# Later transposes of the exchanged activations in the first sequence of a fused eight-core macaron block

**Profiler page.** One profiled execution on the slowest core, in us unless ns is written; L12 is line 12 of the kernel. 1 busy time (PEld: TensorE's weight loads), 2 busy tenths in 40 slices (PEclk: granted clock), 3 DMA queues, 4 the chain that ended last, 5 costly groups with the idle time before them and its releaser, 6 DMA issues.

```text
span 4512.5 us, 69153 instructions; the slowest of 8 cores (4487.7 to 4512.5 us)
## 1 busy us (share of the span) xinstructions
PE 4433.5 (98%) x20535; PEld 2028.3 (45%) x20952; DVE 3224.0 (71%) x5581; ACT 1244.5 (28%) x2103; POOL 91.2 (2%) x144
## 2 busy tenths in 40 slices
PE   8999999999999999999999999999999999999999
PEld 3444444444444444444444444444444444444444
DVE  3656657777778776777777877677777787677766
ACT  2011133222222214322222220532222222242222
POOL 2000000000000000000000000000000000000000
PEclk9999999999999999999999999999999999999999
DMA  9767564576765536457676555465657554554654
GB/s 150 172 160 188 119 183 133 177 204 196 201 194 178 188 131 145 166 179 198 204 207 199 179 178 120 109 209 185 203 185 203 184 175 155 140 134 156 203 166 160
DMA packets 334505, 780.54 MB, mean 173 GB/s; under 512 B 97344, under 2 KB 191552, under 8 KB 333632
## 3 DMA queue, kind: packets, MB, share of 16 engines
q10 hardware_dynamic: 100224, 562.61, 37.7%
q0 software_dynamic: 32192, 98.05, 11.1%
q1 hardware_dynamic: 201728, 115.43, 10.3%
HBM read 687.39 MB, written 123.21 MB: 180 GB/s over the span
## 4 chain that ended last, share of the span: by engine, by line
PE 94%; DMA 3%; issue 1%; DVE 1%; SPq 0%; ACT 0%; DVEq 0%; POOL 0%; ACTq 0%; POOLq 0%
PE BANK L904 45%; PE BANK L951 23%; PE BANK L861 14%; PE BANK L1059 5%; PE BANK L874 4%; PE BANK L913 3%; DMA XSM<-xb 1%; DMA RNG<-wgu_b 1%; DMA xb<-XSM 1%; PE BANK L852 0%; DMA X<-x 0%; SPq L727 0%; PE BANK L839 0%; DVE XN L1386 0%; DVE X L1798 0%
## 5 line engine op out<-in xcount | busy, mean ns | idle before, releaser
L904 PE MATMUL BANK<-XN,RNG 128*128 128x512 bf16 x5457 | 1310.8, 379 | 11.6 <-DMA RNG<-wgu_b 5.7
L904 PE MATMUL BANK<-R,RNG 128*128 128x512 bf16 x4095 | 1007.1, 379 | 5.5 <-DVE BANK L1590 1.2
L904 PEld LDWEIGHTS BANK<-XN,RNG 128*128 128x128 bf16 x5568 | 544.6, 98 | 663.9 <-issue 8.3
L861 PE MATMUL BANK<-XN,RNG 128*128 128x512 bf16 x3004 | 666.4, 380 | 3.7 <-issue 0.2
L951 PE MATMUL BANK<-WD,H 128*128 128x512 bf16 x2730 | 632.5, 379 | 3.0
L904 PEld LDWEIGHTS BANK<-R,RNG 128*128 128x128 bf16 x4176 | 408.6, 98 | 495.1 <-issue 3.9
L951 PE MATMUL BANK<-WD,R 128*128 128x512 bf16 x2043 | 482.8, 380 | 8.4 <-DVE R L1658 4.7
L861 PEld LDWEIGHTS BANK<-XN,RNG 128*128 128x128 bf16 x3072 | 299.9, 98 | 358.0 <-issue 3.6
L1152 ACT ACTIVATE R<-BANK 128x512 f32<-128x512 f32 x348 | 207.6, 597 | 808.0 <-PE BANK L904 807.8
L951 PEld LDWEIGHTS BANK<-WD,H 128*128 128x128 bf16 x2784 | 269.8, 98 | 334.4 <-issue 15.5
L1600 DVE TENSOR_TENSOR R<-R,BANK 128x512 f32<-128x512 f32 x348 | 238.3, 685 | 182.1 <-PE BANK L904 111.9
(11 more groups left out here) (108 smaller groups left out, 3018.9 us busy)
## 6 DMA issues: line engine op xcount, KB each, us to landing
RNG<-wgu_b ACTq DMA_DIRECT2D x348, 896.0 KB, 6.9
WD<-wd_b ACTq DMA_DIRECT2D x196, 768.0 KB, 8.6
xb<-XSM SPq DMA_DIRECT2D x76, 512.0 KB, 4.0
XSM<-xb SPq DMA_DIRECT2D x304, 128.0 KB, 4.9
o<-X POOLq DMA_DIRECT2D x30, 1024.0 KB, 7.4
RNG<-wvq_b ACTq DMA_DIRECT2D x56, 512.0 KB, 4.8
wgu_b<-RNG ACTq DMA_DIRECT2D x24, 896.0 KB, 6.3
RNG<-wgu POOLq DMA_DIRECT2D x36, 512.0 KB, 10.7
```

Of the source, the lines that this page charges most:

```text
L861: mm = t.matmul(out, w[:, 128 * k:128 * (k + 1)], XN[u][:, T * k + 512 * g:T * k + 512 * (g + 1)], start=(k == 0), stop=(k == KC - 1))
L904: mm = t.matmul(out, w[:, 128 * k:128 * (k + 1)], x, start=(k == 0 and j in FIRST), stop=(k == 3), skip_group_check=(j not in FIRST))
```

**Timings so far.**

- measured, median of 3 runs: 4515.48 us (4505.81 to 5129.85)
- the profiled execution: 4514.08 us, span 4512.5 us on its slowest core (core 6)
- spans of the 8 cores: 4487.7 to 4512.5 us
- granted TensorE clock, mean of a core: 0.997 to 1.0
- PE busy: 4433.5 us, 98% of the span
- DVE busy: 3224.0 us, 71%
- ACT busy: 1244.5 us, 28%
- DMA: 16 engines 37.7% + 11.1% + 10.3% by queue; mean 173 GB/s
- chain that ended last: PE 94%, DMA 3%, issue 1%, DVE 1%

**Reference program.**

```python
# x: (32, 2048, 1024) float32; every core takes 4 of the 32 sequences
x = x + 0.5 * ffn(layernorm(x))      # ffn: silu(x @ wg.T) * (x @ wu.T) @ wd.T, hidden 3072,
x = x + attn(layernorm(x))           #      weights are int32 values / 127
x = x + 0.5 * ffn(layernorm(x))      # same weights as the first

def attn(x):                         # 16 heads of 64, D = 1024
    q, v = x @ Wq.T, x @ Wv.T
    state = scan(state * sigmoid(beta) + v, along the sequence)
    y = layernorm(q * state) * ln_gamma + ln_beta
    return (y * silu(x @ Wg.T)) @ Wo.T
```

**Change tried.** All of it acts in the first sequence alone (`s == 0`).
1. In the second gate/up half-stage of the first ffn, the turns of pairs 1, 2, 3 stand after tiles 0, 3, 6 in place of 0, 2, 4 (with the norms of pairs 2, 3 behind the first two), and the three weight sums after tiles 7 to 9 in place of 6 to 8.
2. In the second ffn stage's first down product, the turn of pair 1 stands at place 4 in place of 2, ahead of the norm of pair 3; the turns of pairs 2 and 3 then stand after tiles 3 and 5 of the next half-stage in place of 1 and 3.
3. In the first half's v/q stage the turns of pairs 0 and 1 stand after tiles 5 and 7 in place of 4 and 5; those of pairs 2 and 3, after tiles 6 and 7 before, stand behind the stage.

```diff
@@ between_tiles
             if (s, k) == (0, 0):
                 if hs == 0:
                     return
-                if m in (0, 2, 4):
-                    turn_pair(1, 1, 1 + m // 2)
-                    if m < 4:
-                        norm_pair(1, 1, 2 + m // 2)
-                elif 6 <= m < 9:
-                    sum_down(0, m - 4)
+                if m in (0, 3, 6):
+                    turn_pair(1, 1, 1 + m // 3)
+                    if m < 6:
+                        norm_pair(1, 1, 2 + m // 3)
+                elif 7 <= m < 10:
+                    sum_down(0, m - 5)
...
-                elif m < 5:
-                    turn_pair(l, 0, 2 + m // 2)
+                elif (1 if s else 3) <= m < (5 if s else 7):
+                    turn_pair(l, 0, 2 + m // 2 if s else 1 + m // 2)
@@ between_downs
             if k == 1:
                 if hs == 0:
+                    if i == (2 if s else 4):
+                        turn_pair(l, 0, 1)
                     if i in (0, 4):
                         norm_pair(l, 0, 2 + i // 4)
-                    elif i == 2:
-                        turn_pair(l, 0, 1)
-                    elif s == 0:
+                    elif s == 0 and i % 2:
                         for q in ((0, 1), (2, 3), (4,))[i // 2]:
                             sum_x(1, 1, 1, q)
@@ vq
                     if m < 2:
                         done_moments(4 * s + 1, 1, (2 + m, 6 + m))
-                    else:
+                    elif s or m < 4:
                         norm_step(6 * s + 3, 1, m - 2)
+                    elif m in (5, 7):
+                        norm_step(3, 1, (m - 1) // 2)
@@ attention
             if s == 0:
                 sum_down(1, 3)
                 sum_down(1, 4)
+                norm_step(3, 1, 4)
+                norm_step(3, 1, 5)
```

**Estimate beforehand.** TensorE, busy for 98% of the span, was taken to bound the kernel. Savings of 6.2 + 8.2 + 7.6 = 22.0 us, less 2 to 3 us for new small waits, gave 4496 us, in a range of 4483 to 4511.

**Outcome.** Change in run time: -0.22%.

The changed kernel took 4501.62 us (median of 15 runs); its ratio to the kernel before is 0.9978, with a 95% interval of 0.9969 to 0.9987. That is 9.9 us (0.0022 of 4511.3), where 19.5 had been forecast. The profiled execution took 4501.62 us, with spans of 4475.5 to 4500.1 us. Averaged over the eight cores, the span went from 4501.5 to 4489.0 us.

What follows compares the result with a forecast made beforehand.

Steps and rivals of the forecast that it cites:

- What bounds the kernel: Whole span: TensorE, busy 98%; its 21.1 us of waits from 150 to 1000 us all blamed on VectorE work behind late transposes.
- Second term: Strassen down product: waits of 4.4 and 1.1 us go, and 2.7 us of lowered clock with them; 8.2 us together.
- Third term: First sequence's v/q stage: TensorE's 6.6 us wait for the last product goes, with about 1 us of lowered clock; 7.6 us.
- First term: First ffn's second gate/up half-stage: three tiles (about 20.6 us) outlast a round of 18.7 us, so two waits go; 6.2 us.
- allowance: 2 to 3 us taken off the sum for new small waits, as later turns set back fetches and GpSimd's weight loads.
- The turn behind tile 0: First ffn's second gate/up half-stage: this turn stays, and so does its share of the 9.0 us of TensorE waits.
- The way to a slower kernel: Second down weights' load set back some 12 us; TensorE stalls 10 to 20 us, its clock drops: 4520 us; no separate chance.

**Why the prediction was half right.**

The forecast was 19.5 us less (4515.48 to 4496); the measured gain is 9.9 us, a ratio of 0.9978 (0.9969 to 0.9987). The gain comes from the two later stages: on the mean of the eight cores the Strassen down product and the v/q stage each became 5.0 us shorter, and the first stage 1.7. The forecast had been 8.2, 7.6 and 6.2 us, 22.0 in all, less 2 to 3 for new small waits. So the direction held; the mechanism held in the two later stages, with both sizes too large for the chip; and it failed in the first stage.

**What bounds the kernel: right, but for one wait.** TensorE is busy nearly throughout, and on the slowest core waited 21.1 us between 150 and 1000 us. The forecast put all of it down to VectorE work that stood behind late transposes. That is so for 20.0 us; the other 1.1, in the Strassen down product, stayed on all eight cores when the transposes had moved, and its cause was not looked for. The waits of 4.4 and 6.6 us in the two later stages went.

**Second term, the turn in the Strassen down product, forecast 8.2 us: nearly right on the core it was read from, too large for the chip.** The stage went from 45.0 to 37.6 us there (7.4 us): the wait of 4.4 us went, the one of 1.1 us stayed, and 16 us that had run at a mean granted clock of 0.83 after the stop ran at 1.00. By the Trainium skill, page "TensorE: Matmul & The Clock Gate", section "Part 1: The HAM clock gate", TensorE runs at a lower clock after it has stood idle; the row of 0.83 behind the stop (a mean of time at 1.2 and at 2.4 GHz), and of 1.00 without it, agrees. But the mean of the eight cores gained 5.0 us (42.6 to 37.6), since other cores had been stopped for less.

**Third term, the turns behind the v/q stage, forecast 7.6 us: the same.** 155.2 to 147.3 us on that core (7.9), 151.1 to 146.1 on the mean (5.0), and only 2.7 against the 148.9 us that this stage, unchanged, took in a kernel in which only the first stage's turns had been moved. On the slowest core two errors cancelled, more or less: the lowered clock had been put at 1 us, where the stretch from 596 to 604 us, behind the stop, had a granted clock of 0.50 and 0.65 (up to 4 x 0.50 + 4 x 0.35 = 3.4 us lost), and new waits of 1.6 us came in.

**First term, three tiles between turns in the first gate/up half-stage, forecast 6.2 us: wrong, and the largest single miss** (4.5 of the 10.3 us that the three stages fell short on the mean of the cores, 8.0 of 8.5 on the slowest). The step was: a round of normalize, store, fetch and turn takes 18.7 us, three tiles take 20.6, so the transposes find their data landed. The stage went from 92.4 to 90.7 us on the mean of the cores, and from 94.0 to 95.8 on the slowest. With this part alone the kernel measured 0.9997 of before (0.9986 to 1.0007); with the two others alone 0.9985 (0.9973 to 0.9997). VectorE's idle in front of this stage's transposes was 29.6 us a core before and 29.2 after.

Two things were wrong in that step. The first is the 20.6 us: they count from a turn that runs on time, and the first of the three turns, left where it was, did not. VectorE sat idle 10.2 us in front of it on the mean of the cores, then caught up, and came to the second turn only 12.4 to 13.7 us after the first, on every core. A round of 18 us still left a wait.

The second is that the round's length was taken as a constant. The next fetch starts only once the turn before it is done, so a turn that stands later starts the next round later, and in this stage that round meets weight loads, weight saves, and at the start a 3 MB save of down weights. The starts of the three turns lay 18.2 and 18.2 us apart before (means of eight cores), 20.6 and 24.7 after: the room was used up. With the turns one tile later still, the stage took 91.5 us, and on one core the store took 14.3 us and the fetch 15.9.

What settles that the late first turn was the main part: with eleven twelfths of the 3 MB save's bytes moved out of this stage, and its place in the queue kept, the changed kernel's half-stage fell to 84.2 us (from 90.7), VectorE's idle to 10.1 us, and the time to 0.9961 of before (0.9944 to 0.9979); with the whole save moved it was 83.8 us on six cores and 0.9959 (0.9944 to 0.9974). The first turn then ran 13 us earlier (at 161.7 us instead of 174.9, core 6), and the second 20.7 us after it without idle, on all eight cores. The fetch of the first round had taken 16.4 us beside the save's 16.0. The Trainium skill, page "DMA: Bandwidth & Descriptors", section "Queues, rings and completion order", says that each DMA engine goes round the queues that have work, a packet at a time; a fetch in one queue that is slowed by a save in another, the two landing within 1.5 us of each other, agrees with that.

**What the prediction had only in its allowance:** a second way from a late turn to TensorE. VectorE, once free, also forms weight sums; the tile's save to HBM (9.5 us) waits for them, and the load over it (10.8 us) for the save. The 2 to 3 us taken off for small waits named these weight loads, and on the mean of the cores they came to 2.4 us. But the first term's waits for products fell by only 3.4 us on the mean (6.7 to 3.4), so that little was left; on the slowest core TensorE waited 4.4 us for a weight load where 4.9 us of waits for products had gone. With the save's bytes moved no core waited for such a load.

**The turn behind tile 0:** it was said to stay and to keep its share of TensorE's 9.0 us, and it did: 2.8 us before, 3.4 after on the slowest core. In VectorE's idle it was the largest of the stage's three turns (10.2 us of 27.1 on the mean, after), and spacing could not reach it; only the lighter traffic did.

**The slowest core's rows as the chip's rows:** the sum of 22.0 us was read on one core that waited 21.1 us; the eight cores waited 7.4 to 23.3 us, 15.7 on the mean. Over eight cores the three stages gained 11.7 us (1.7 + 5.0 + 5.0), near the 12.5 us by which the mean span fell. Beside the 4.5 us of the first term this is the other half of the miss: 3.2 and 2.6 us in the second and third. What was needed was a reading of the other cores, of which two had not waited at all in the third stage for the last product and one only 1.3 us, where the slowest waited 6.6.

**The way to a slower kernel did not come about:** GpSimd's load of the second down weights was issued at 441.1 us instead of 431.9, and TensorE went into that down product at 483.0 us without a wait.

What stays open: which of the remaining transfers (weight saves of 896 KB, weight loads of 512 KB) stretch the later rounds, which on some cores still held VectorE for up to 15.7 us with the big save's bytes moved. This was not tried. The first stage is also uneven between cores in every kernel here, and what picks the slow core was not looked at.

**What to carry to other kernels.**

Before a consumer is moved back to "where its data should have landed", ask whether the next transfer starts behind that consumer: if it does, the move shifts the next round too, and its length must be read under the traffic that it will then meet. Ask too when the consumer's engine really comes back: after a late transfer it catches up, and comes to the next one sooner than the producer's pace says. Look at what else is in flight during the slow transfer first; taking one bulk save out of the way was worth more here (6.5 us of the stage) than any place of the transposes that was tried. Sum savings over all cores, not from the slowest core's rows alone.

**What the runs showed of the hardware.**

A 512 KB fetch in four DMAs had its slowest quarter land in 7.6 us at one time of the stage in the kernel before; in the changed kernel, with a 3 MB save issued beside it (16.0 us), that took 16.4 us and landed within 1.5 us of the save, and 5.1 us with a twelfth of the save's bytes in the save's place. A store of 512 KB took 2.8 us at 154 us of the span and 14.3 us in another kernel of the same stage. The spread between cores that do the same work was 13 us in a stage of 83 us (82.9 to 95.8); the granted clock in it was 1.00 on the fastest core and 0.95 on the slowest. Behind a wait of 6.6 us TensorE's granted clock was 0.50 and 0.65 in the next two stretches of 4 us.
